# A selective scan on eight cores: side work of TensorE in single-tap slices, C rows by DMA, two decays kept ahead of each silu burst

### Which function is being tuned?

```python
def _mamba(tokens, p):                       # tokens: [B, L=1024, C=96]
    tn = layernorm(tokens) * lw + lb
    xh, z = split(tn @ ipw.T)                # 192 inner channels each
    xh = silu(depthwise_causal_conv(xh, cw, taps=4) + cb)
    dbl = xh @ xpw.T                         # 12 for dt, 16 for B, 16 for C
    dt = softplus(dbl[..., :12] @ dtw.T + dtb)
    A = -exp(alog)                           # 16 states per channel
    for l in range(L):                       # the scan
        s = s * exp(dt[l] * A) + (dt[l] * xh[l]) * B[l]
        y[l] = sum_over_states(s * C[l])
    y = (y + xh * dsk) * silu(z)
    return y @ opw.T
```

### Which lines change?

- The convolution of turn 1 stands beside the steps one tap at a time (before: two taps, one, one); the B/C projection of turn 1 one tile at a time; the output projection of turn 0 one block of 128 tokens at a time. All six z projections of turn 0 and the first two blocks of gathered tokens are done ahead of step 0 in PSUM banks that are free then, and the softplus of tile 1 begins there.
- The C rows are no longer projected a second time by TensorE with weights repeated four times (`xpc`). The B/C block with its C rows is stored to DRAM, and four DMAs read the C rows back into the 128 partitions of `cres`.
- For the two steps behind each silu burst (now beside 9, 30 and 64) ScalarE computes the decays before the burst, as whole rows of 1024, into a new SBUF buffer `dAx` of two rows; DVE scans these steps from there.
- The first three B slots are loaded one after the other: the second is issued when the first has landed, the C rows right behind the first.
- In the softplus, one operation of GpSimd (`e + 1 - 1`) becomes two activations of ScalarE. Half of the column-order copy of the input goes from DVE to ScalarE.

```diff
-Z_AT = {-3: 0, -2: 1, -1: 2, 0: 3, 1: 4, 2: 5} | {54 + u: 6 + u for u in range(2 * TILES)}
-SPLUS = {1: 3, 2: 15, 3: 36, 4: 48, 5: 62}
-DT_AT = {at + h: (i, h) for i, at in SPLUS.items() for h in range(2)}
-GATHER_AT = {5 + u: u for u in range(4)}
-CONV_FIRST = [9, 12, 17, 20, 23, 26]
-CONV_AT = {at + q: (n, taps) for n, at in enumerate(CONV_FIRST) for q, taps in enumerate(((0, 1), (2,), (3,)))}
-SILU_AT = {6: "z0", 30: "x1", 61: "z1"}
-BC_AT = {32: 0, 33: 1}
-C_AT = {34: 0, 35: 1}
-CAST64_AT, CAST96_AT, SUB_AT = 39, 41, {39: 0, 41: 1}
-OUT_AT = {50: 0, 51: 1, 52: 2, 53: 3}
+SPLUS = {1: -1, 2: 15, 3: 37, 4: 47, 5: 65}
+Z_AT = {57 + u: 2 * TILES + u for u in range(2 * TILES)}
+DT_AT = {at + h: (i, h) for i, at in SPLUS.items() if i > 1 for h in range(2)}
+GATHER_AT = {1: 2, 2: 3}
+CONV_AT = {at + tap: (n, tap) for n, at in enumerate([3, 7, 11, 17, 21, 25]) for tap in range(TAPS)}
+BC_AT = {31 + TILES * h + j: (h, j) for h in range(2) for j in range(TILES)}
+OUT_AT = {49 + 2 * n + q: (n, q) for n in range(4) for q in range(2)}
+SILU_AT = {9: "z0", 30: "x1", 64: "z1"}
+AHEAD = [at + n for at in SILU_AT for n in (1, 2)]
+HALVES = [(g, h) for g in range(STEPS) if g not in AHEAD for h in range(2)]
+FIRST = {g: q for q, (g, h) in enumerate(HALVES) if h == 0}
+STORE_AT, CHI_AT, CAST64_AT, CAST96_AT, SUB_AT = 45, 42, 44, 46, {45: 0, 47: 1}
...
+            def store_bc(t):
+                sp.wait_ge(bcs_done, 2 * t + 2)
+                sp.dma_start(d["bc"][t], bcs[0:2 * BC, :]).then_inc(bc_out[t], 16)
+                sp.wait_ge(bc_out[t], 16)
+
+            def load_c(t):
+                if t:
+                    sp.wait_ge(ccast_done, 2)
+                for n in range(4):
+                    sp.dma_start(cres[n * BC:(n + 1) * BC, :], d["bc"][t, BC:2 * BC]).then_inc(cres_in[t], 16)
...
+            store_bc(0)
+            load_b(0)
+            load_c(0)
+            sp.wait_ge(brep_in[0], 32)
+            load_b(1)
+            sp.wait_ge(brep_in[1], 32)
+            load_b(2)
+            for g in range(R_RING, STEPS):
+                if g == STORE_AT:
+                    store_bc(1)
+                    load_c(1)
+                sp.wait_ge(first_dBx if g == R_RING else dBx_done, max(g - R_RING, 1))
+                load_b(g)
...
-            for h in range(2):
-                for j in range(TILES):
-                    mm = pe.matmul(half(crep, h), xpc[:, 0, j, :], half(xh[:, j, :], h), start=j == 0, stop=j == TILES - 1)
-                mm.then_inc(c_mm, 1)
...
+            def decay_ahead(g):
+                i, s, t, j = place(g)
+                n = AHEAD.index(g)
...
+                if n >= 2:
+                    act.wait_ge(scan_done, AHEAD[n - 2] + 1)
+                nc.scalar.activation(dAx[:, n % 2, :], dt[:, i % DT_RING, :], ACT.Exp,
+                                     scale=aneg[:, t, j, s:s + 1]).then_inc(ahead_done, 1)
+
+            def decays(g):
+                if g in AHEAD:
+                    return
+                if g:
+                    decay(FIRST[g] + 1)
+                n = g + 1
+                while n in AHEAD:
+                    decay_ahead(n)
+                    n += 1
+                if n < STEPS:
+                    decay(FIRST[n])
...
-            act.wait_ge(c_mm, 2)
-            nc.scalar.copy(cpart[:, 0, :], crep[:, :]).then_inc(chi_done, 1)
-            for u in range(3):
+            for u in range(2):
+                copy_z(u)
+            first_c(0)
+            for u in range(2, 4):
                 copy_z(u)
             decay(0)
             decay(1)
-            cast_c(0, 0)
+            for u in range(4, 2 * TILES):
+                copy_z(u)
...
                     if g == first + 4:
                         act.wait_ge(abs_done, 2 * i + 2)
                         nc.scalar.activation(e_sp, e_sp, ACT.Exp, scale=-1.0).then_inc(exp_done, 1)
+                        act.wait_ge(exp_done, 2 * i)
+                        act.wait_ge(dt_done, i)
+                        nc.scalar.activation(r_sp, e_sp, ACT.Identity, bias=1.0).then_inc(r_step, 1)
+                        act.wait_ge(r_step, i)
+                        nc.scalar.activation(r_sp, r_sp, ACT.Identity, bias=minus[:, :]).then_inc(exp_done, 1)
```

More of the change, by code:

```diff
@@ L128, in mamba @@
         one = sb("m_one", [XR, 1])
+        minus = sb("m_minus", [P, 1])
         bst = sb("m_bst", [C, 2, 6])
@@ L162, in mamba @@
         hst = sb("m_hst", [P, H_RING, L])
+        dAx = sb("m_dAx", [P, 2, L])
         y = zs
@@ L234, in mamba @@
         bc_out = [sem(f"m_bc_out{t}") for t in range(TURNS)]
-        c_mm = sem("m_c_mm")
-        cres_done = sem("m_cres_done")
+        cres_in = [sem(f"m_cres_in{t}") for t in range(TURNS)]
         chi_done = sem("m_chi_done")
@@ L243, in mamba @@
         exp_done = sem("m_exp_done")
+        r_step = sem("m_r_step")
         ln_done = sem("m_ln_done")
@@ L249, in mamba @@
         dA_done = sem("m_dA_done")
+        ahead_done = sem("m_ahead_done")
         first_dBx = sem("m_first_dBx")
@@ L289, in dA_half @@
             return dA[:, (q % DA_RING) * HALF:(q % DA_RING + 1) * HALF]
+        z_banks = [dA_half(0), dA_half(1), half(crep, 0), half(crep, 1), work[:, :], spare[0]]
         def z_bank(u):
-            return spare[0] if u == 1 else work[:, :]
+            return z_banks[u] if u < 2 * TILES else work[:, :]
         @block.sync
@@ L306, in _ @@
             for dst, src in ((prm[:, :, :, :], "prm"), (xpw[:, :, :, :], "xpw"), (dtw[:, :, :, :], "dtw"),
-                             (one[:, :], "one"), (xpc[:, :, :, :], "xpc"), (pickf[:, :, :], "pick"), (wout[:, :, :, :], "wout")):
+                             (one[:, :], "one"), (pickf[:, :, :], "pick"), (wout[:, :, :, :], "wout")):
                 sp.dma_start(dst, d[src]).then_inc(w_ld, 16)
@@ L317, in _, with load_b @@
             sp.dma_start(d["tok"].rearrange("(k p) c -> p k c", p=P), tokT).then_inc(tok_out, 16)
[L319 to L328, removed]
+            def store_bc(t):
[7 more added lines that the diff above has]
+                    sp.dma_start(cres[n * BC:(n + 1) * BC, :], d["bc"][t, BC:2 * BC]).then_inc(cres_in[t], 16)
+            def load_b(g):
+                _, s, t, _ = place(g)
                 for q in range(2):
@@ L395, in _ @@
             pe.wait_ge(tn_done, 2)
-            pe.wait_ge(col_done, 1)
+            pe.wait_ge(col_done, 2)
             pe.wait_ge(pad_set, 2)
@@ L412, in _ @@
             pe.wait_ge(tok_done, 2)
-            pe.wait_ge(w_ld, 16 * 7)
+            pe.wait_ge(w_ld, 16 * 6)
             for j in range(TILES):
@@ L431, in project_z @@
                 j, h = divmod(v, 2)
-                if u == 2:
-                    pe.wait_ge(z_done, 1)
-                elif u > 2:
+                if u == 0:
+                    pe.wait_ge(taps_done, (TAPS - 1) * DVE_TILES)
+                elif 4 <= u < 2 * TILES:
+                    pe.wait_ge(bcs_done, 2 if u == 4 else 1)
+                elif u == 2 * TILES:
+                    pe.wait_ge(fe_done, KT // 2)
+                elif u > 2 * TILES:
                     pe.wait_ge(z_done, u)
@@ L446, in replicate @@
                     pe.wait_ge(pick_done, 1)
+                    pe.wait_ge(gat_done, 2)
                 if g:
@@ L470, in total, with output, turn_tokens @@
                     mm.then_inc(skip_mm, 1)
-            def output(t, n, out):
+            def output(t, n, q, out):
                 pe.wait_ge(gated, TILES * (t + 1))
[L475 to L479, removed]
+                for j in range(TILES):
+                    mm = pe.matmul(out[:, q * 2 * C:(q + 1) * 2 * C], y[:, j, bass.ts(2 * n + q, P)],
+                                   wout[:, t, j, :], start=j == 0, stop=j == TILES - 1)
+                if q:
+                    mm.then_inc(out_mm, 1)
+            def turn_tokens(u, dst):
+                way, h = divmod(u, 2)
+                pe.wait_ge(gat_in[way], 16 * KT)
+                for kt in range(KT // 2):
+                    mm = pe.transpose(dst[0:C, bass.ts(kt, P)], gat[:, way, KT // 2 * h + kt, :], ident[:, :])
+                mm.then_inc(gat_mm, 1)
             def beside(g):
                 if g in Z_AT:
[L484 to L487, removed]
+                    project_z(Z_AT[g])
                 if g in DT_AT:
@@ L505, in beside @@
                     u = GATHER_AT[g]
-                    way, h = divmod(u, 2)
-                    if u:
+                    if u == 2:
+                        pe.wait_ge(z_done, 5)
+                    else:
                         pe.wait_ge(gat_done, u)
[L509 to L513, removed]
@@ L514, in beside @@
-                    mm.then_inc(gat_mm, 1)
+                    turn_tokens(u, work)
                 if g in CONV_AT:
-                    n, taps = CONV_AT[g]
+                    n, tap = CONV_AT[g]
                     j, h = divmod(n, 2)
-                    if n == 0:
+                    if n == 0 and tap == 0:
```

(118 more changed lines are left out.)

35 lines of the change are left out of this document (15 added, 20 removed).

### What did one profiled run look like?

The page is one execution under the profiler, slowest core; times in us unless marked ns, Lnnn a source line. Parts: engine busy times, 40 slices in busy tenths (PEclk is TensorE's granted clock), DMA queues, the critical chain, the costliest instruction groups (busy, mean ns, idle before and its releaser), DMA issues. The chain is left out here.

```text
span 626.5 us, 7022 instructions; the slowest of 8 cores (610.8 to 626.5 us)
## 1 busy us (share of the span) xinstructions
PE 523.2 (84%) x2450; PEld 276.3 (44%) x2450; DVE 446.0 (71%) x446; ACT 287.2 (46%) x565; POOL 337.9 (54%) x221
## 2 busy tenths in 40 slices
PE   4992788989978975699967775767989999999996
PEld 3430233333323431255323322322856776987794
DVE  1654968899979797978968999999525434653562
ACT  1552576354464554344654434343113542675264
POOL 2167638979976489859876998662041006000300
PEclk9996697999998998979968999999999999799888
DMA  8438532482584234733762487550015000000000
GB/s 190 118 60 189 153 101 62 127 210 73 157 211 103 67 104 137 183 88 101 160 177 67 100 207 190 130 146 33 14 39 200 12 2 1 2 2 1 2 2 14
DMA packets 22211, 61.59 MB, mean 98 GB/s; under 512 B 7104, under 2 KB 7936, under 8 KB 21920
## 3 DMA queue, kind: packets, MB, share of 16 engines
q1 hardware_dynamic: 21408, 59.97, 37.0%
q0 software_dynamic: 768, 1.18, 1.1%
HBM read 59.89 MB, written 1.25 MB: 98 GB/s over the span
## 5 line engine op out<-in xcount | busy, mean ns | idle before, releaser
L834 POOL TENSOR_TENSOR m_dBx<-m_dtx,m_brep 128x1024 f32<-128x1024 f32 x95 | 223.9, 2366 | 44.8 <-DVE m_hst L962 17.9
L464 PE MATMUL m_acc<-m_hst,ident 128*128 128x512 f32 x384 | 193.2, 629 | 0.0
L663 ACT ACTIVATE m_dA<-m_dt,m_aneg 128x512 f32<-128x512 f32 x192 | 125.3, 686 | 132.8 <-DVE m_hst L955 87.2
L955 DVE TENSOR_TENSOR_SCAN m_hst<-m_dA,m_dBx 128x1024 f32<-128x1024 f32 x64 | 146.2, 2284 | 14.9 <-ACT m_dA L663 12.4
L935 DVE TENSOR_TENSOR m_hst<-m_hst,m_crep 128x1024 f32<-128x1024 f32 x96 | 115.3, 1201 | 16.7 <-PE m_crep L450 16.7
L450 PE MATMUL m_crep<-m_cpart,m_pick 128*128 128x512 bf16 x192 | 61.4, 403 | 67.6 <-DVE m_hst L935 61.0
L464 PEld LDWEIGHTS m_acc<-m_hst,ident 128*128 128x128 f32 x384 | 77.5, 202 | 66.3 <-issue 52.4
L450 PEld LDWEIGHTS m_crep<-m_cpart,m_pick 128*128 128x128 bf16 x192 | 12.5, 98 | 142.1 <-DVE m_hst L935 106.1
L1485 POOL COPY t_xw<-t_xnp 97x100 f32<-97x100 f32 (+2 forms) x66 | 15.5, 291 | 101.4 <-DVE t_xnp L1600 101.4
L962 DVE TENSOR_TENSOR_SCAN m_hst<-m_dA,m_hst,m_dBx 128x512 f32<-128x512 f32 x32 | 41.0, 1283 | 14.7 <-ACT m_dA L663 13.7
L958 DVE TENSOR_TENSOR_SCAN m_hst<-m_dA,m_dBx 128x512 f32<-128x512 f32 x32 | 39.0, 1218 | 2.1 <-POOL m_dBx L834 2.1
(11 more groups left out here) (268 smaller groups left out, 722.1 us busy)
## 6 DMA issues: line engine op xcount, KB each, us to landing
m_brep<-bc SPq DMA_DIRECT2D x192, 256.0 KB
t_table<-in_table SPq DMA_DIRECT2D x1, 1526.0 KB, 7.7
m_cw<-in_convw SPq DMA_DIRECT2D x2, 672.0 KB, 8.3
t_table<-in_table SPq DMA_DIRECT2D x1, 1045.5 KB, 9.9
m_hst<-in_w_in SPq DMA_DIRECT2D x1, 672.0 KB, 6.0
m_wout<-in_wout SPq DMA_DIRECT2D x1, 576.0 KB, 11.2
m_brep<-in_inv_flip SPq DMA_DIRECT2D x1, 512.0 KB, 3.4
t_wqkv<-in_wqkv SPq DMA_DIRECT2D x1, 504.0 KB, 4.6
```

The source lines that it names most:

```text
L464: mm = pe.matmul(half(acc, h), ident[:, :], half(hst[:, g % H_RING, :], h), start=s == 0, stop=s == NS - 1)
L663: nc.scalar.activation(dA_half(q), half(dt[:, i % DT_RING, :], h), ACT.Exp, scale=aneg[:, t, j, s:s + 1]).then_inc(dA_done, 1)
L834: pool.tensor_tensor(dBx[:, g % B_RING, :], dtx[:, i % DTX_RING, :], brep[:, g % R_RING, :], ALU.mult).then_inc(dBx_done, 1)
L955: dve.tensor_tensor_scan(out, dA[:, a * HALF:(b + 1) * HALF], inp, 0.0, ALU.mult, ALU.add).then_inc(scan_done, 1)
```

### How long did it take before?

| what | before |
|---|---|
| time, median of 3 runs | 622.43 us |
| profiled execution, its time | 628.3 us |
| its span on the slowest core (core 1) | 626.5 us |
| spans of the eight cores | 610.8 to 626.5 us |
| busy: PE / DVE / ACT / POOL | 523.2 / 446.0 / 287.2 / 337.9 us |
| first scan starts, last multiply by C starts | 61.9 us, 440.2 us |
| a full scan, a scan in two halves, a multiply by C on DVE | 2.28, 1.22 + 1.28, 1.20 us |

### What did the forecast say?

The prediction took VectorE's (DVE's) waits in the 96 in-order steps of the first layer's selective scan to set the end. Its terms, -6 - 12 - 9 + 3 = -24 us, gave near 597 us, range 584 to 610.

### Faster or slower?

The kernel now needs 2.9% less time.

The changed kernel takes 604.56 us (603.67 to 606.87, 4 runs); in the same comparison the kernel before took 623.24 us. The ratio is 0.9709, with a 95% interval of 0.9668 to 0.9751: 18.7 us less. Runs in which the cores of one die show a lower granted clock than the others and take longer are left out of all times here. In the profiled executions the median of the eight cores' spans went from 615.6 to 597.2 us.

What follows compares the result with a forecast made beforehand.

Steps and rivals of the forecast that it cites:

- The decays ahead of the silu bursts: First layer's scan, three silu bursts: two decays kept ahead outlast each burst, winning 12 of 18.2 us of DVE's waits.
- The start: Ahead of the first scan: paced B slots and no C matmuls remove most of ScalarE's 7.00 us idle; 6 us won.
- TensorE's side work: Scan steps: slices of one tap or tile and no second C projection give back 9 of DVE's 16.7 us wait.
- The softplus on ScalarE: Each softplus: two passes over 128x1024 move from GpSimd to ScalarE, 2.1 us each softplus; 3 us lost.

### Why was the prediction right on the time, and wrong in two of its steps?

The kernel was predicted at 597 us, with a range of 584 to 610; it took 604.56 us, and the kernel before took 623.24 us beside it. The forecast was a sum of four terms, -6 (start) - 12 (silu bursts) - 9 (TensorE) + 3 (softplus) = -24 us; from 622.43 us that gives 598.4, not 597. The direction and what sets the end were right: DVE's waits in the 96 steps of the scan. The measured gain of 18.7 us comes from that loop, first to last multiply by C, which fell from 367.85 to 346.35 us in the median core.

**Main cause.** DVE waits less for TensorE (13.45 to 2.2 us), for ScalarE's decays (18.15 to 7.55 us) and for GpSimd (4.05 us to none), and six scans that read their decays from SBUF give 7.0 us of that back. With TensorE's coarse slices put back alone the loop was 7.05 us longer, 353.4 us; with the decays kept ahead taken out alone it was 4.7 us longer, 351.05 us. The whole times of these two kernels, 608.02 and 605.67 us, lie above 604.56 us with intervals that overlap its own, so it is the loop that shows the parts.

**The decays ahead of the silu bursts, counted as 12 us: wrong.** Two steps behind each burst get their decays before it, in a new buffer. The step took the idle time of DVE as the whole cost and left out where the scan reads from. The idle time did go: 12.9 us at the bursts fell to none, and DVE's waits for decays fell by 10.6 us in all, in the median core. But the buffer lies in SBUF, and a scan with both operands there waits, inside its own instruction, for the GpSimd product beside it: 2.3 to 6.7 us instead of 2.28. With GpSimd held back over these scans the four of the later two bursts took 2.28 or 2.29 us on all cores, which shows the cause. Net, the buffer is worth 4.7 us of the loop, by the run without it. The Trainium skill, page "SBUF — State Buffer", section "Who interferes with whom", states this rule for VectorE instructions with two SBUF inputs; these scans agree with it.

**The start, counted as 6 us: wrong.** The C rows come by DMA instead of a second projection, and the first B slots are loaded one after the other. The step took the slowest core's stand-still of ScalarE (7.0 us) for the start of all cores, and took the C rows by DMA as the smaller cost. The stand-still was there on three of eight cores; five cores lost their time in a subtraction of VectorE with two SBUF inputs, 4.7 to 8.1 us instead of 1.22, beside three GpSimd products in a row. Both are gone after the change, but the wait for the C rows that took their place, 5.1 to 8.2 us, is there on all eight cores. The first multiply by C came 2.9 us earlier on the slowest core and 0.75 us later on the median one. Without the pacing the kernel took 603.86 us; with the C rows issued ahead of the first B slot ScalarE waited 1.8 to 3.3 us and DVE waited up to 4.8 us for B instead. What made ScalarE stand still before is not settled; with the C rows first it was back on two cores (7.35 and 5.4 us) although the B slots were paced.

**TensorE's side work, counted as 9 us: right, a little small, and hardly by the second C projection.** The wait fell by 11.25 us. The side work beside the steps was cut into single taps, tiles and blocks, and the second C projection dropped. Slices carry 4.3 us of that wait, and 1.65 us at the gates, by the run with coarse slices alone. The second C projection, named in the same step, carries little as a load: with as much put back as two steps of idle matmuls beside the coarse slices, the wait grew by 0.3 us. The rest, about 6.7 us, lies mostly where heavy steps stood in a row: beside the output projection DVE waited 4.9 us when its four blocks stood beside four steps in a row and 0.82 us when the same blocks stood beside every other step. That is read from traces, not tested by a run of its own, and TensorE's granted clock has a part in it: 0.5 for 43.5 us of the loop before and for 23.0 us after.

**The softplus on ScalarE, counted as 3 us lost: right.** Two passes of ScalarE replace one of GpSimd for each tile. In the slowest core three scans wait 0.87, 0.66 and 0.87 us behind ScalarE's three passes of 1.04 to 1.15 us, 2.4 us in all, apart from the first tile's. What the step left out is the other side: GpSimd has a pass of 3.63 us less for each tile, and DVE's waits for its products fell from 4.05 us to none. No run put that operation back alone.

The sum came close in part by luck: two missed terms (12 counted for about 4.7, 6 counted for nothing in the median core) stood against two that were larger than counted (TensorE 11.25 for 9, GpSimd 4.05 for nothing).

### What carries over to other kernels?

Before a buffer is moved from PSUM to SBUF to be early, see what else its reader takes from SBUF: where that gives a VectorE instruction two SBUF operands while GpSimd streams beside it, compare the durations of the instruction and not only the idle time around it, since this wait is booked as busy. Cut side work so that no step has more of it than the loop can take up; a heavy step or two with light ones around them can be nearly free (0.3 us for two steps with 2.7 us of side work each), so look for heavy steps in a row (2.8 to 7.4 us for four here, 0.82 us for the same four in every other step). And read a start on every core: the stall of 7 us on the slowest core was not there on five of eight, which lost as much elsewhere or nothing.

### What did the runs show of the hardware that was not expected?

- An SBUF-fed scan of 128x1024 waited not for one GpSimd product but for a row of them: 6.74 us, to 2.15 us behind the end of three products in a row (7.03 us).
- It goes the other way too: on core 3 of the changed kernel a scan of this kind that began while GpSimd stood still took 2.29 us, and the four GpSimd products from then on, with that scan and the next of its kind beside them, took 12.50 us in a row, where one alone takes 2.36 us.
- The same conflict stood in the kernel before, hidden as busy time: 8.09 us for a subtraction of 64x1024 that takes 1.22 us alone.
- C rows of 512 KB and the first B slot, sent in either order, exchanged their waits (5.1 to 8.2 us for ScalarE one way, up to 4.8 us for DVE the other); what the transfers of the start share was not tried.
